# More streamed columns in three small products of a convolution and Nyström-attention kernel

## The edit

The product with w streams `wblk` three times over, 102 columns instead of 34, except for the last product of a bank, which has no room for it and stays at 34. Results are written 64 columns apart, so the copies land where the next product writes later. The net's last product repeats its two columns 64 times instead of 16 (128 columns), again overwritten by the next one. The tracked product multiplies the whole state, 80 columns instead of 16; the first 64 are not read. Stationary operands, instruction counts, and what VectorE reads stay as they are.

```diff
--- before.py
+++ after.py
@@ -1201,8 +1201,8 @@
                     for i in range(PU):
                         for r in head_rows:
                             c0 = i % PAIRS * WIDE
-                            ins = eng.matmul(ps_p[2 * un + i // PAIRS][r, c0 + LM:c0 + SG], a_cur[r, un, i, :],
-                                             st[r, un, i, LM:SG], start=True, stop=True, skip_group_check=True)
+                            ins = eng.matmul(ps_p[2 * un + i // PAIRS][r, c0:c0 + SG], a_cur[r, un, i, :],
+                                             st[r, un, i, :], start=True, stop=True, skip_group_check=True)
                     ins.then_inc(s_zw[un], 1)
 
                 def transpose_a(body, un):
@@ -1282,9 +1282,12 @@
                     for t in range(2):
                         for p in range(PAIRS):
                             c0 = (t * PAIRS + p) * LM
-                            ins = eng.matmul(ps_w[un][j][:, c0:c0 + 2 * D + 2],
+                            copies = 1 if (t, p) == (1, PAIRS - 1) else 3
+                            cols = wblk.shape[3]
+                            ins = eng.matmul(ps_w[un][j][:, c0:c0 + copies * cols].rearrange("p (o c) -> p o c", c=cols),
                                              e1t[:, p, (2 * j + t) * P:(2 * j + t + 1) * P],
-                                             wblk[:, un, j * PAIRS + p, :], start=True, stop=True,
+                                             wblk[:, un, j * PAIRS + p, :].rearrange("p (o c) -> p o c", o=1)
+                                             .broadcast_to([P, copies, cols]), start=True, stop=True,
                                              skip_group_check=True)
                     ins.then_inc(s_o[un], 1)
 
@@ -1331,8 +1334,8 @@
                         eng.wait_ge(s_hc[un], (LAYERS - 1) * (g + 1))
                         for t in range(UT):
                             c0 = (un * UT + t) * 2 * D
-                            ins = eng.matmul(ps_f[0][:, c0:c0 + 2 * D], src[:, un, t * P:(t + 1) * P],
-                                             fwl[:, :].rearrange("p (o i) -> p o i", o=1).broadcast_to([P, D, 2]),
+                            ins = eng.matmul(ps_f[0][:, c0:c0 + P], src[:, un, t * P:(t + 1) * P],
+                                             fwl[:, :].rearrange("p (o i) -> p o i", o=1).broadcast_to([P, LM, 2]),
                                              start=True, stop=True, skip_group_check=True)
                     ins.then_inc(s_hl, 1)
```

## The computation

```python
x = x + conv(group_norm(x))
t = layer_norm(x)                        # tokens
attn1, attn2, attn3 = softmax(q @ kl.T), softmax(ql @ kl.T), softmax(ql @ k.T)
z = attn2.T / init_scale
for _ in range(6):                       # Newton, pseudo-inverse of attn2
    az = attn2 @ z
    z = 0.25 * z @ (13*I - az @ (15*I - az @ (7*I - az)))
out = attn1 @ z @ (attn3 @ v)            # w = z @ (attn3 @ v)
t = t + out_project(out + conv33(v))     # and the skip
h = features(layer_norm(t))
for i in range(7): h = h @ W[i].T + b[i] # relu after all but the last
t = t + one_hot(round(h)) * mask
```

## The kernel as it stood

| | before |
|---|---|
| median of 3 runs | 954.67 us (950.75 to 955.61) |
| profiled execution | 954.1 us, span 952.4 us |
| mean granted TensorE clock | 0.863 |
| busy: TensorE, its weight loads | 788.7 us (83%), 584.8 us (61%) |
| busy: VectorE, ScalarE, GpSimd | 592.8 (62%), 481.3 (51%), 369.8 us (39%) |

### Profiler output for the unedited kernel

The page is one execution under the profiler, slowest core; times in us unless marked ns, Lnnn a source line. Parts: engine busy times, 40 slices in busy tenths (PEclk is TensorE's granted clock), DMA queues, the critical chain, the costliest instruction groups (busy, mean ns, idle before and its releaser), DMA issues. The chain is left out here.

```text
span 952.4 us, 30932 instructions
## 1 busy us (share of the span) xinstructions
PE 788.7 (83%) x12618; PEld 584.8 (61%) x12618; DVE 592.8 (62%) x2065; ACT 481.3 (51%) x1353; POOL 369.8 (39%) x781
## 2 busy tenths in 40 slices
PE   3279999999997986685997998997988998988746
PEld 2146666666655536575776777866867867767432
DVE  3057878787877224556767757756766578676320
ACT  1037777777776214443546355364464465552503
POOL 1035454645453003324534444435443445444230
PEclk9689999999999797877988879798797699897757
DMA  4421212121211003112122122122122122221000
GB/s 136 114 80 57 79 51 84 47 80 56 66 37 45 12 20 90 45 52 55 28 61 53 49 71 65 51 52 66 38 56 63 45 55 57 47 55 32 23 1 22
DMA packets 58949, 52.28 MB, mean 55 GB/s; under 512 B 9144, under 2 KB 50616, under 8 KB 58808
## 3 DMA queue, kind: packets, MB, share of 16 engines
q1 hardware_dynamic: 58808, 50.31, 18.7%
HBM read 19.62 MB, written 15.21 MB: 37 GB/s over the span
## 5 line engine op out<-in xcount | busy, mean ns | idle before, releaser
L1188 PE MATMUL quad<-dt,s 64*64 64x80 f32 x3072 | 93.6, 270 | 15.5 <-DVE dt L1512 10.6
L1675 POOL TENSOR_TENSOR et<-st,less 128x64 f32<-128x64 f32 x96 | 30.7, 320 | 188.0 <-DMA sx<-st 187.6
L1188 PEld LDWEIGHTS quad<-dt,s 64*64 64x64 f32 x3072 | 80.6, 163 | 35.7 <-issue 33.8
L1188 PE MATMUL quad<-st 64*64 64x80 f32 x3072 | 81.3, 249 | 10.2 <-DVE st L1525 5.8
L1188 PEld LDWEIGHTS quad<-st 64*64 64x64 f32 x3072 | 69.7, 146 | 25.0 <-issue 22.1
L491 PE MATMUL bank<-pad,wconv 64*64 64x256 f32 x1152 | 79.8, 400 | 3.3 <-ACT xc L840 3.2
L1274 PE MATMUL bank<-ident,e 128*128 128x128 f32 x256 | 49.9, 336 | 36.5 <-ACT e L1421 36.4
L1285 PE MATMUL bank<-wblk,e1t 128*128 128x34 f32 x512 | 76.4, 315 | 1.4 <-ACT e1t L1429 1.4
L1285 PEld LDWEIGHTS bank<-wblk,e1t 128*128 128x128 f32 x512 | 73.5, 231 | 4.2 <-ACT e1t L1429 2.2
L1511 DVE SCALAR_TENSOR_TENSOR dt<-sx,quad 128x256 f32<-128x256 f32 x96 | 40.2, 419 | 54.1 <-DMA sx<-st 48.6
L1390 ACT ACTIVATE s<-quad 128x256 f32<-128x256 f32 x96 | 36.9, 385 | 59.2 <-PE quad L1188 59.1
(11 more groups left out here) (212 smaller groups left out, 1872.6 us busy)
## 6 DMA issues: line engine op xcount, KB each, us to landing
sx<-st SPq DMA_DIRECT2D x192, 80.0 KB, 2.1
xs<-in_x SPq DMA_DIRECT2D x32, 256.0 KB, 3.4
q_dram<-qsb SPq DMA_DIRECT2D x16, 256.0 KB, 2.0
a_dram<-a_st SPq DMA_DIRECT2D x16, 256.0 KB, 3.3
b_a<-a_dram SPq DMA_DIRECT2D x16, 256.0 KB, 2.9
b_q<-q_dram SPq DMA_DIRECT2D x16, 256.0 KB, 3.3
out<-fin SPq DMA_DIRECT2D x8, 512.0 KB, 4.2
band<-toep SPq DMA_DIRECT2D x8, 288.0 KB, 3.4
```

Source lines behind the costliest of these rows:

```text
L1188: ins = eng.matmul(ps_p[2 * un + crossed][c, cols(i)], lhs(r, crossed * PAIRS + i), rhs(r, crossed * PAIRS + i), start=True, stop=True, sk ...
```

## Timing with the edit

Run time went down by 3.3%.

| | before | after |
|---|---|---|
| median on the chip | 955.14 us (4 runs, 950.75 to 956.46) | 922.84 us (4 runs, 919.01 to 927.79) |
| ratio, 95% interval | | 0.967 (0.961 to 0.973) |
| profiled execution, its span | 954.1 us, 952.4 us | 920.7 us, 918.9 us |
| mean granted TensorE clock | 0.863 | 0.919 |
| time at the lower clock, 2 x (1 - clock) x span | 261 us | 149 us |

The kernel is 3.3% faster.

The account below looks back on a forecast made before the run. The prediction took TensorE, at a mean clock of 0.85, to bound the kernel from about 410 us. 45 us from restored clock, a third back as waits leaving 30, less 3 for columns, gave about 927 us, range 900 to 948.

Parts of the forecast that it names:

- Bound by TensorE beyond 400 us, at a clock with falls: From about 410 us TensorE bounds the kernel; mean clock 0.85, some 150 us of 500 us low, 60% of it erased.
- Columns that cost little: The three widened products: 3 us for the product with w, perhaps 3 us for the others, together +6 us at most.
- A low stretch of 10 us shrinks by about 5 us: From inside the product with w at 546 us to near 557.8 us: a 10 us low stretch loses about 5 us.
- 90 us of low clock give back 45 us: In the stage from about 410 us, erasing 60% of 150 us at the lower clock gives 90/2 = 45 us.
- A third comes back as waits, 15 us: Once TensorE is quicker, about a third of the 45 us returns as waits for VectorE and ScalarE, leaving 30.
- Only the products with w decide: Falls stand beside the changed products; the clock follows streamed columns and stays up through the products with w.
- The strongest rival: Gaps and small tiles before the product cause the falls; only added columns remain, 959 us; slower was given 0.05.

## Looking back

### Why the prediction was right, and where a term was off

The main cause of the gain is that TensorE's clock no longer falls in and behind the products with w, once these stream 102 columns in the time that 34 took at full clock (1.97 us for 16 records). With this product alone widened the kernel took 930.99 us, a ratio of 0.968 (0.960 to 0.977) to the kernel before; with it alone put back to 34 columns the ratio was 0.994 (0.989 to 0.998); the whole change has 0.967. Between 400 and 830 us 10 of 18 falls of the clock stood in such a product or just behind it before, and none of 7 after.

- **Bound by TensorE beyond 400 us, at a clock with falls: right.** The prediction put 150 us of the lower clock there and expected 90 us to go. Over the whole profiled execution the time at the lower clock went from 261 to 149 us, 112 us less, with 12618 records in both. The stage itself, from 400 us on, had more of it than the prediction put there: read in slices 203 us, as the mean of one hundred microseconds was taken for 500 us, and the clock is low for most of the last 50 us. It went to 87 us, 116 us less; the forecast of 60% gone fits (57%), that of 90 us was low.
- **Columns that cost little: right.** The prediction allowed 6 us at most for all three products and put 3 in the sum. Sixteen records of the product with w take 1.97 us at 34, 68 and 102 columns. The tracked product went from 1.11 to 1.32 us for 32 records, 0.21 x 16 = 3.4 us, and the net's last from 1.97 to 2.05 us, 0.08 x 8 = 0.6 us. That is 4.0 us together. The Trainium skill, in "TensorE: Matmul & The Clock Gate", section "LDWEIGHTS (loading the stationary operand)", says that the time of a weight load depends on its columns and not on its rows. The equal times at three stream widths agree with a load of 128 columns each time setting the pace; no run here varied the load.
- **A low stretch of 10 us shrinks by about 5 us: right.** The stretch from the long product with w to the net's first layer went from 12.0 to 7.3 us, the product itself from 5.74 to 3.76 us.
- **90 us of low clock give back 45 us: both the 90 and the half were mis-sized, and the two nearly cancel.** 112 us less at the lower clock took 38.7 us off TensorE's busy time (788.7 to 750.0 us), 0.35 us for each and not 0.50; with the 4.0 us that the columns added put back, it is 42.7 / 112 = 0.38. Where TensorE ran without a gap the price was nearly the one forecast: the stretch from the long product with w on, low from about 547.6 to 557.8 us, gave back 4.7 us, 0.46 for each. But part of the low time lay where TensorE waited and costs less: from 518 to 520 us the clock was at 0.50 in the kernel before and TensorE busy 1.33 of 2.00 us. How the whole 112 us divide was not followed up. The Trainium skill, in the same page, section "HAM oscillation — how this bites in real kernels", prices throttled time at (1 - 1.2/2.4) of its length. As an estimate by that rule it would be 56 us here; the span fell by 33.5 us, and the measurement decides.
- **A third comes back as waits, 15 us: too much.** TensorE's time without work rose from 163.7 to 168.9 us, 5.2 us. So 38.7 - 5.2 = 33.5 us is what the span lost. This is the term that was furthest off. VectorE and ScalarE had room in the low stretch: from 550 to 552 us of the kernel before they were busy 0.57 and 0.00 of 2.00 us.
- **The sum came out close, in part by luck.** The prediction was 927 us, with 45 less 15 less 3, which is 27 us; what was measured is 42.7 less 4.0 less 5.2 in the profile, 33.5 us, and 922.84 us as the median. The 45 is near 42.7 only because too little low time (90 for 112 us) met too high a price for it (0.50 for 0.38); the waits, 10 us too many, are what is left of the miss.
- **Only the products with w decide: too simple.** The strongest rival said that the gaps and small tiles ahead of them make the clock fall, so that nothing is won. It failed as a forecast (959 us), but not wholly as a mechanism: with the tracked product alone widened the kernel took 947.04 us (0.988, 0.982 to 0.994), and three of six long products with w, still at 34 columns, ran at full clock. The two together gave 0.967 (0.958 to 0.977), no more than the product with w alone (0.968), which would fit if they act in part on the same falls; the noise of about 1% leaves open whether the tracked product adds something.

What stays open: the column count at which the effect begins, as nothing between 34 and 68 was run, why the clock, in one execution, falls in one product of 34 columns and not in the next, and why further widening raised the granted clock (0.895 with the product with w alone, 0.919 with all three) without a time to match. No run here separated the streaming from what the extra writes to PSUM do, if they do anything.

### What to carry to other kernels

Look at the granted clock beside the busy share: a TensorE that is busy all the time can still be at half clock. In this kernel ten of 18 falls between 400 and 830 us stood at products that stream 34 columns in the pace of a load of 128; most of the others stood at waits of TensorE, and seven falls at waits were left after the change. Where the load sets the pace and the output has room that is overwritten anyway, streaming the moving operand two or three times cost nothing here that can be seen (1.97 us for 16 records at each width); try it first on the longest run of such products, one product at a time, since a second widening may bring little more (here 0.967 after 0.968), and another, here the net's last alone, nothing (1.001). Here the span fell by 33.5 us for 112 us less at the lower clock: about a third is a safer price for it than half.

### What the runs showed of the hardware

- The clock fell while TensorE was recorded as busy without a gap: in the kernel before it was 0.90 of full in the slice from 546 us and 0.50 in the one from 548 us, each with 2.00 of 2.00 us busy, in a product of 34 columns. A wait of 0.97 us had ended 2 us before that fall; the falls from 527.1 and 752.4 us, also inside such products, had no wait over 0.3 us in the 5 us before them. The Trainium skill ("TensorE: Matmul & The Clock Gate", section "What's actually happening") says that the clock is set by how busy the array has been of late. By this trace the busy share of the profile is not that measure, since more columns in the same busy time kept the clock up.
- The same program with 34 columns both kept and lost the clock in the same place of its schedule: 5.79 and then 3.76 us for the same 32 records, 68 us apart, with the tracked product and the net's last widened.
- A slice without any work need not bring the fall at once. In the kernel before TensorE did nothing from 584 to 586 us and the clock stayed at 1.00; in the kernel after it did nothing from 566 to 568 us and the next slice had 0.74.
- More columns kept the clock up, but where it had fallen at a wait they did not spare the product: 32 records of 102 columns from 841.10 us took 7.04 us, where they took 3.76 us at full clock.

The busy time by stretch of the kernel before (the stretch and its length in us; busy us of PE, PEld, DVE, ACT and POOL with their records; granted clock, DMA share, GB/s): first a stretch with waits at the lower clock, then the fall from 527.1 us and, from 547.6 us, the one in a full stretch, then the empty slice.

```profile
518.00:520.00 2.00, 1.33 (x30) 1.10 (x23) 1.39 (x5) 1.12 (x4) 1.73 (x6) 0.50 0.00 0
...
526.00:528.00 2.00, 2.00 (x15) 2.00 (x16) 1.60 (x7) 0.77 (x2) 1.63 (x6) 0.78 0.97 226
...
548.00:550.00 2.00, 2.00 (x12) 2.00 (x11) 1.27 (x6) 0.38 (x1) 0.60 (x2) 0.50 0.40 122
550.00:552.00 2.00, 2.00 (x13) 1.93 (x17) 0.57 (x3) 0.00 (x0) 0.59 (x2) 0.50 0.76 224
...
584.00:586.00 2.00, 0.00 (x1) 0.00 (x1) 1.90 (x7) 1.39 (x3) 1.52 (x5) 1.00 0.17 41
586.00:588.00 2.00, 1.96 (x40) 1.48 (x41) 1.49 (x6) 1.58 (x5) 0.99 (x5) 1.00 0.03 8
```
